# Fourier layers of a four-layer image kernel: the second image's residual rows move into the tile of the normalised image, results are made in place there, and the later layers take the images in the other order

## The chip, the cores and the metric

The kernel runs on the 8 cores of one Trainium2 chip, four cores to a die. Each core has TensorE (PE, with its weight loads listed as PEld), VectorE (DVE), ScalarE (ACT), GpSimd (POOL) and SyncE, whose queue (SPq in the rows) issues nearly all DMAs here. Every core computes 4 of the 32 images in full, and for the first layer's batch statistics it also goes over all 32. The metric is the device time of the slowest core in microseconds, as the median of the runs.

## The reference, cut to what matters

All is float32. `x` has the shape 32 x 192 x 64 x 64. Four layers follow each other, each a residual one on a group-normalised input:

```python
# --- layer 0 (conv_preact) ---
x = x + _L0_conv_ref(_gn(x), ...)   # depthwise + pointwise convolution, batch norm
# --- layer 1 (conv_preact) ---
x = x + _L1_conv_ref(_gn(x), ...)   # Fourier layer
# --- layer 2 (conv_preact) ---
x = x + _L2_conv_ref(_gn(x), ...)   # WKV recurrence over the 4096 tokens, both directions
# --- layer 3 (conv_preact) ---
x = x + _L3_conv_ref(_gn(x), ...)   # Fourier layer
```

A Fourier layer is, in its core:

```python
x1 = _c1x1(x, conv1_w)                                # 192 -> 48 channels
x_0, x_05, x_1 = (x1[:, :C0], x1[:, C0:C1 - C0], x1[:, C1 - C0:C1])
Fre = _frft2d(x_05.astype(C64), angle)                # fractional transform
mag, pha = (jnp.abs(Fre), jnp.angle(Fre))
...
ifrft = jnp.abs(_frft2d(Fre_out, -angle))
fre = jnp.fft.rfft2(x_1)                              # and a plain one
...
return _c1x1(jnp.concatenate([x_0o, ifrft, x_1o], axis=1), conv2_w)   # 48 -> 192
```

Layers 1 and 3 have the same form, and so the same code with other weights.

## The kernel before

**Tiling.** Two images of 192 channels make a pair of 384 rows, held as 3 tiles of 128 partitions (`TILES` = 3) by 4096 pixels: 6144 KB. A core owns two pairs. The code counts them with `i` = 0 and 1, and the title's "first" and "second image" are these pairs. One SBUF tile, `held` (128 x 3 x 4096), is handed from layer to layer. In the Fourier layers it is called `x`, in the WKV layer `xn`. The layers' outputs lie in HBM (`after` in the rows, `out` for the last).

**Layer 0** leaves its result for pair 0 in `held`. **A Fourier layer** (`fourier_layer`; tiles `f1_...` in layer 1, `f3_...` in layer 3, both `f_...` in the rows) normalises `x` in place, multiplies it down to 48 channels (`conv1`), and while it does so SyncE loads pair 1 into the same tile, piece by piece as the pieces of pair 0 are used up (L709). From the end of `conv1` of pair 1 nobody reads `x` again. Each pair goes through `forward`, `polar`, `mixing`, `inverse` and `final`. PE's order is forward(0), conv1(1), mixing(0), inverse(0), forward(1), final(0), mixing(1), inverse(1), final(1).

**final(i)** has 8 steps `j` of 512 pixels, each of three row tiles `t`, so 24 units `m`. PE transposes a piece of `cat_rows` (L996), ACT copies it to SBUF, PE multiplies it up to 192 channels into two PSUM banks per unit (L1008), and DVE adds bias and the layer's input with two SCALAR_TENSOR_TENSOR instructions (`results`, L1197). In layer 1 DVE also takes statistics of each finished unit for the next group norm (`see`, L1209, BATCH_NORM_STATS2). The four PSUM banks of `vec_ps` are a ring, so PE waits until DVE has read two banks before it writes two more. final(0) is woven into polar(1); final(1) runs alone at the layer's end.

**The input's rows for final** are read again from HBM, 768 KB for each step `j` (`load_again`, L689), and results are made in place in them. Pair 0 uses the two buffers of `again`. Pair 1 uses four: the two of `again`, and two in the tile `half_way`, which are free only once `inverse(1)` is through. With `visit(i, j)` naming buffer and round, SyncE does, strictly in program order:

```python
def final_traffic(i):
    ahead = 2 + 2 * i
    for j in range(ahead):
        load_again(i, j)
    for j in range(8):
        b, _ = visit(i, j)
        sp.wait_ge(vec_free, vec_ring.after(i, "final", 6 * (j + 1)))
        sp.dma_start(dst[...], again_at(b)).then_inc(stored[b], 16)
        if j + ahead < 8:
            load_again(i, j + ahead)
```

`load_again` waits for the store that last left the buffer, and `results` waits for the load when `t` is 0. Steps 4 to 7 of pair 1 therefore each need: results made, store landed, load landed.

**Hand-over.** Between `final_traffic(0)` and `final_traffic(1)` layer 1 loads its finished pair 0 back into `x` with one DMA of 6144 KB (L717), since the WKV layer (`wkv_layer`) takes pair 0 first and finds it there. The WKV layer likewise leaves its pair 0 for layer 3. All of the layers store their statistics by pair number (`raw_seen`, `gn.raw`). Each layer is a block of its own: the next one begins when all engines are through and SyncE has seen its stores land.

Of the kernel before, what the change touches and what calls it, by code (L numbers as in the profile page):

```python
# [13 lines left out]
TILES = 3  # L14
# [19 lines left out]
class GroupNorm:  # L34
# [4 lines left out]
    def __init__(self, nc, sb, sem, pairs):  # L39
# [475 lines left out]
def fourier_layer(nc, x, x_in, x_out, par, tag, raw_in, raw_out=None, pairs=PAIRS):  # L515
# [6 lines left out]

    G = 16
# [30 lines left out]
    with ExitStack() as ctx:  # L554
# [18 lines left out]
        gn = GroupNorm(nc, sb, sem, pairs)  # L573
# [30 lines left out]
        again_in = [sem(f"again_in{b}") for b in range(4)]  # L604
        stored = [sem(f"stored{b}") for b in range(4)]

        def visit(i, j):

            if i == 0:
                return j % 2, j // 2
            return j % 4, (4 if j % 4 < 2 else 0) + j // 4

        def again_at(b):
            if b < 2:
                return again[:, b]
            return halves[:, 1536 * (b - 2):1536 * (b - 1)].rearrange("p (t n) -> p t n", t=TILES)
# [52 lines left out]
        def _(sp):  # L672
# [18 lines left out]
            def final_traffic(i):  # L691
                ahead = 2 + 2 * i
                for j in range(ahead):
                    load_again(i, j)
                for j in range(8):
                    b, _ = visit(i, j)
                    sp.wait_ge(vec_free, vec_ring.after(i, "final", 6 * (j + 1)))
                    sp.dma_start(dst[i, :, :, 512 * j:512 * j + 512], again_at(b)).then_inc(stored[b], 16)
                    if j + ahead < 8:
                        load_again(i, j + ahead)  # L700
# [22 lines left out]
            for b in range(4):  # L723
                sp.wait_ge(stored[b], 16 * (visit(1, 4 + b)[1] + 1))
# [1413 lines left out]
```

## Time and profile before

| | |
|---|---|
| median of 3 runs | 2610.37 us (2610.13 to 2798.05) |
| profiled execution, slowest core | 2608.61 us |
| its span, first to last instruction (core 4) | 2606.8 us |
| spans of the 8 cores | 2590.5 to 2606.8 us |
| mean granted PE clock of core 4 | 0.921 |
| busy: PE, DVE, ACT, POOL | 83%, 78%, 63%, 15% |
| layer 1: first and last DMA of SyncE for its 768 KB steps | 1126.8 to 1431.6 us |
| layer 3: the same | 2298.4 to 2601.6 us |

Times within the span are microseconds from its start. A row of a timeline gives start, duration, engine, source line, operation, `out<-in`, shape, count, and in brackets the idle time just before it with what ended it. "DMA to landing" runs from the issue of a transfer to its semaphore. PEclk is the granted TensorE clock as a share of the full one: 1.00 is 2.4 GHz and 0.50 is 1.2 GHz. Two of the five sections of the page matter most here: the DMA issues by line, and the chain of work that ended last.

### The profile page before, as it was taken

What the parts mean: (1) busy time and instruction counts of PE and PEld (TensorE: products, weight loads), DVE (VectorE), ACT (ScalarE), POOL (GpSimd) and SP (SyncE); (2) the same over time, 40 slices, a digit from 0 to 9 for tenths busy, and PEclk for the clock granted to TensorE, in tenths of its full rate; (3) what the DMA queues carried; (4) which work ended last, traced back from release to release, by engine and by line L of the source; (5) the groups of instructions that cost most, each with busy time, mean ns of one, the idle gap of its engine ahead of it and who ended that gap; (6) DMA issues with size and microseconds to landing.
All of it is one profiled execution on the core that took longest, in us unless ns stands there. A gap on an engine that the chain in (4) does not pass through costs nothing. (4 is left out here: it accounts for less than half of the span.)

```text
span 2606.8 us, 64477 instructions; the slowest of 8 cores (2590.5 to 2606.8 us)
## 1 busy us (share of the span) xinstructions
PE 2162.2 (83%) x26828; PEld 1493.2 (57%) x26828; DVE 2029.1 (78%) x4439; ACT 1641.0 (63%) x2505; POOL 401.5 (15%) x915
## 2 busy tenths in 40 slices
PE   2899999999999999675665679878898978775765
PEld 2799999999999955375553332333332322175553
DVE  5999999999899536665666599999999997665554
ACT  4999999999999612144422476776767775434422
POOL 2444444444444200000000000000000000000000
PEclk9999999999999989897777799999999998887778
DMA  8777777777777523250255200103121216650235
GB/s 269 242 236 241 236 239 235 239 237 234 239 238 239 183 93 130 99 174 1 81 210 164 57 12 21 61 8 130 39 103 41 101 41 217 201 173 1 85 109 170
DMA packets 117314, 380.00 MB, mean 146 GB/s; under 512 B 10272, under 2 KB 23328, under 8 KB 114208
## 3 DMA queue, kind: packets, MB, share of 16 engines
q1 hardware_dynamic: 110112, 363.30, 42.8%
q10 hardware_dynamic: 6912, 12.59, 1.3%
q8 instruction: 212, 3.47, 0.6%
q14 instruction: 78, 0.64, 0.1%
HBM read 312.50 MB, written 63.36 MB: 144 GB/s over the span
## 5 line engine op out<-in xcount | busy, mean ns | idle before, releaser
L273 ACT ACTIVATE stat_patches<-stat_patches,stat_shift,stat_rstd 128x384 f32<-128x384 f32 x1024 | 635.3, 692 | 85.7 <-POOL stat_shift L259 85.7
L412 DVE BATCH_NORM_STATS2 stat_raw<-stat_patches 64x6 f32<-64x384 f32 x1024 | 489.3, 534 | 24.7 <-DMA stat_patches<-patches 24.5
L302 PE MATMUL stat_conv_ps<-stat_patches,held 128*64 128x64 f32 x12288 | 414.2, 224 | 6.5 <-ACT stat_patches L273 5.5
L302 PEld LDWEIGHTS stat_conv_ps<-stat_patches,held 128*64 128x64 f32 x12288 | 384.8, 139 | 11.7 <-ACT stat_patches L273 6.5
L319 PE MATMUL stat_gram_ps<-stat_y 128*128 128x129 f32 x2048 | 296.8, 288 | 0.0
L319 PEld LDWEIGHTS stat_gram_ps<-stat_y 128*128 128x128 f32 x2048 | 247.9, 191 | 17.4
L279 ACT ACTIVATE stat_y<-stat_conv_ps 128x384 f32<-128x384 f32 x256 | 218.0, 852 | 3.7 <-PE stat_conv_ps L302 3.7
L446 DVE COPY stat_y<-stat_conv_ps 128x384 f32<-128x384 f32 x256 | 211.3, 826 | 7.3 <-PE stat_conv_ps L302 7.3
L257 POOL TENSOR_TENSOR stat_rstd<-stat_var,stat_half 128x8 f32<-128x8 f32 x128 | 213.2, 1666 | 10.7
L1790 DVE TENSOR_TENSOR_SCAN wkv_past<-wkv_own,wkv_past,wkv_gap 128x512 f32<-128x512 f32 x168 | 214.5, 1277 | 0.0
L1692 PE MATMUL wkv_frac_ps<-wkv_past,wkv_past_diag 128*128 128x512 f32 x288 | 163.2, 649 | 60.1 <-DVE wkv_past L1790 60.0
L324 PE MATMUL stat_gram_ps<-stat_y 128*64 128x65 f32 x2048 | 173.9, 228 | 0.0
L323 PE MATMUL stat_gram_ps<-stat_y 128*64 128x64 f32 x2048 | 173.7, 228 | 0.0
L1008 PE MATMUL f_vec_ps<-f_planes,f_conv 64*64 64x256 f32 x768 | 87.4, 569 | 98.1 <-DVE f_again L1197 65.2
L323 PEld LDWEIGHTS stat_gram_ps<-stat_y 128*64 128x64 f32 x2048 | 138.4, 137 | 31.1
L1693 PE MATMUL wkv_frac_ps<-wkv_own,wkv_ident 128*128 128x512 f32 x288 | 154.2, 618 | 0.0
L1692 PEld LDWEIGHTS wkv_frac_ps<-wkv_past,wkv_past_diag 128*128 128x128 f32 x288 | 48.6, 195 | 161.4 <-DVE wkv_past L1790 121.9
L324 PEld LDWEIGHTS stat_gram_ps<-stat_y 128*64 128x64 f32 x2048 | 138.4, 137 | 0.0
L1758 DVE TENSOR_TENSOR_SCAN wkv_top<-wkv_col,wkv_top,wkv_kvg 128x512 f32<-128x512 f32 x96 | 123.3, 1285 | 8.0 <-ACT wkv_kvg L1482 7.8
L1492 ACT ACTIVATE wkv_own<-wkv_gap,wkv_col 128x512 f32<-128x512 f32 x96 | 69.2, 720 | 88.5 <-DVE wkv_gap L1764 87.4
L1504 ACT ACTIVATE wkv_ratio<-wkv_frac_ps 128x512 f32<-128x512 f32 x96 | 57.0, 593 | 104.7 <-PE wkv_frac_ps L1693 104.6
L74 POOL TENSOR_TENSOR f_gn_rstd<-f_gn_var,f_gn_half 128x3 f32<-128x3 f32 x4 | 3.4, 851 | 745.3 <-DVE f_gn_sq L87 745.3
(278 smaller groups left out, 4187.8 us busy)
## 6 DMA issues: line engine op xcount, KB each, us to landing
stat_patches<-patches SPq DMA_DIRECT2D x256, 768.0 KB, 4.7
f_again<-after SPq DMA_DIRECT2D x24, 768.0 KB, 5.8
held<-after SPq DMA_DIRECT2D x20, 768.0 KB, 8.5
after<-wkv_h ACTq DMA_DIRECT2D x48, 256.0 KB, 2.0
wkv_h_again<-after SPq DMA_DIRECT2D x16, 768.0 KB, 7.8
after<-f_again SPq DMA_DIRECT2D x12, 768.0 KB, 6.0
out<-f_again SPq DMA_DIRECT2D x12, 768.0 KB, 6.6
held<-L_toeplitz SPq DMA_DIRECT2D x1, 6144.0 KB, 24.8
```

What stands on the lines that cost most here:

```text
L257: pool.tensor_tensor(rstd[:, d % 2, :], var[:, :], half[:, :], ALU.pow).then_inc(scale_steps, 1)
L273: ins = act.activation(at, at, ACT.Relu, bias=shift[:, n // 2 % 2, k:k + 1], scale=rstd[:, n // 2 % 2, k:k + 1])
L279: act.activation(to, of, ACT.Copy).then_inc(read_act, 1)
L302: ins = pe.matmul(conv_ps[64 * image:64 * image + 64, b % BANKS, PATCHES * c:PATCHES * (c + 1)], toeplitz[:, CHUNK * (s % CHUNKS) + GROUP ...
L319: ins = pe.matmul(bank[:, 0:2 * B3 + 1], here[:, n, 0:2 * B3], here[:, n, B3:CH + 1], start=(n == 0), stop=(n == PATCHES - 1), skip_group_ ...
L323: pe.matmul(bank[0:64, CORNER:CORNER + B3], a, a, start=False, stop=(n == PATCHES - 1), skip_group_check=True)
L324: ins = pe.matmul(bank[64:128, CORNER:CORNER + B3 + 1], c, here[:, n, 2 * B3:CH + 1], start=False, stop=(n == PATCHES - 1), skip_group_che ...
L412: ins = dve.bn_stats(raw[:, s % 2, image * JOBS + g, :], patches[0:64, s % BUFFERS, image, GROUP * g:GROUP * (g + 1), :].rearrange("p c n ...
L446: dve.tensor_copy(to, of).then_inc(read_dve, 1)
L1692: pe.matmul(frac_ps[:, which, :], past_diag[:, t, :], past[:, d, which, :], start=True, stop=False)
L1693: pe.matmul(frac_ps[:, which, :], ident[:, :], own[:, u % 3, which, BODY[d]], start=False, stop=True)\
L1790: dve.tensor_tensor_scan(flip(d, past[:, d, which, :]), flip(d, own[:, u % 3, which, SHIFTED[d]]), flip(d, gap[:, u % 2, :]), past[:, d, w ...
```

## The change

The order in which a layer takes the pairs becomes a table: `order = (0, 1)` in layer 1, `(1, 0)` in the WKV layer and in layer 3. Where a layer addresses HBM rows or statistics it now uses `order[i]`; in what follows `i` is the position and not the pair's number.

In both Fourier layers the second pair's input rows are loaded into `x` (in two halves of 3072 KB each) as soon as the last `conv1` product has been made, `results` adds in place there, and the stores are made from there. `visit`, `again_at`, the two buffers in `half_way` and the 6144 KB load L717 are gone: layer 1 now ends with its second pair in `held`, which is the one that the WKV layer takes first. It leaves its first-taken pair, number 1, for layer 3.

```diff
-    def __init__(self, nc, sb, sem, pairs):
+    def __init__(self, nc, sb, sem, pairs, order):
+        self.order = order
...
-            ins = dve.bn_aggr(self.mv[:, t, :], self.raw[:, i, t, :, :])
+            ins = dve.bn_aggr(self.mv[:, t, :], self.raw[:, self.order[i], t, :, :])
...
+    order = (0, 1) if raw_out is not None else (1, 0)
...
-        again_in = [sem(f"again_in{b}") for b in range(4)]
+        again_in = [sem(f"again_in{b}") for b in range(2)]
+        back_in = [sem(f"back_in{half}") for half in range(2)]
         stored = [sem(f"stored{b}") for b in range(4)]
 
-        def visit(i, j):
-            if i == 0:
-                return j % 2, j // 2
-            return j % 4, (4 if j % 4 < 2 else 0) + j // 4
-
-        def again_at(b):
-            if b < 2:
-                return again[:, b]
-            return halves[:, 1536 * (b - 2):1536 * (b - 1)].rearrange("p (t n) -> p t n", t=TILES)
+        def rows_at(i, j):
+            return again[:, j % 2] if i == 0 else x[:, :, 512 * j:512 * j + 512]
...
-            def load_again(i, j):
-                b, before = visit(i, j)
-                sp.wait_ge(stored[b], 16 * before)
-                if b >= 2 and not before:
-                    sp.wait_ge(vec_made, vec_ring.end(i, "inverse"))
-                elif raw_out is not None and before:
-                    sp.wait_ge(out_seen, (8 * i + j + 1 - (4 if i and j >= 4 else 2)) * TILES)
-                sp.dma_start(again_at(b), src[i, :, :, 512 * j:512 * j + 512]).then_inc(again_in[b], 16)
...
+            def load_again(j):
+                sp.wait_ge(stored[j % 2], 16 * (j // 2))
+                if raw_out is not None and j >= 2:
+                    sp.wait_ge(out_seen, (j - 1) * TILES)
+                sp.dma_start(again[:, j % 2], src[order[0], :, :, 512 * j:512 * j + 512]).then_inc(again_in[j % 2], 16)
...
-            final_traffic(0)
-            if raw_out is not None:
-                sp.wait_ge(act_made, act_ring.end(pairs - 1, "conv1"))
-                for s in stored[:2]:
-                    sp.wait_ge(s, 4 * 16)
-                sp.dma_start(x[:, :, :], dst[0]).then_inc(handed_on, 16)
-            final_traffic(1)
+            load_again(0)
+            load_again(1)
+
+            sp.wait_ge(act_made, act_ring.end(pairs - 1, "conv1"))
+            for half in range(2):
+                piece = slice(2048 * half, 2048 * half + 2048)
+                sp.dma_start(x[:, :, piece], src[order[1], :, :, piece]).then_inc(back_in[half], 16)
+            for i in range(pairs):
+                for j in range(8):
+                    sp.wait_ge(vec_free, vec_ring.after(i, "final", 6 * (j + 1)))
+                    sp.dma_start(dst[order[i], :, :, 512 * j:512 * j + 512], rows_at(i, j)).then_inc(stored[2 * i + j % 2], 16)
+                    if i == 0 and j + 2 < 8:
+                        load_again(j + 2)
...
-                    b, before = visit(i, j)
-                    if t == 0:
-                        dve.wait_ge(again_in[b], 16 * (before + 1))
-                    rows = again_at(b)[:, t, :].rearrange("p (a k n) -> p k a n", a=4, k=2)
+                    if t == 0 and i == 0:
+                        dve.wait_ge(again_in[j % 2], 16 * (j // 2 + 1))
+                    elif t == 0:
+                        dve.wait_ge(back_in[j // 4], 16)
+                    rows = rows_at(i, j)[:, t, :].rearrange("p (a k n) -> p k a n", a=4, k=2)
```

In the WKV layer each edit has the same form, for example:

```diff
-                    sp.dma_start(xn[:, t, :], rows[i, :, t, :]).then_inc(x_in_s[t], 16)
+                    sp.dma_start(xn[:, t, :], rows[order[i], :, t, :]).then_inc(x_in_s[t], 16)
```

SyncE's queue in layer 1, first place: behind the loads of the second pair into `held` and the first two of `f_again`. `f_again` is the tile `again`, `after` an HBM tensor, and 128x3x512 a step of 768 KB. Before:

```order
L709 DMA held<-after 128x3x512 [waits f1_x_in3,f1_act_made]
L689 DMA f_again<-after 128x3x512 [waits f1_stored0]
L689 DMA f_again<-after 128x3x512 [waits f1_stored1]
L698 DMA after<-f_again 128x3x512 [waits f1_vec_free]
L689 DMA f_again<-after 128x3x512 [waits f1_out_seen,f1_stored0]
```

Now:

```order
L687 DMA held<-after 128x3x512 [waits f1_x_in3,f1_act_made]
L678 DMA f_again<-after 128x3x512 [waits f1_stored0]
L678 DMA f_again<-after 128x3x512 [waits f1_stored1]
L695 DMA held<-after 128x3x2048 [waits f1_act_made]
L695 DMA held<-after 128x3x2048
L699 DMA after<-f_again 128x3x512 [waits f1_vec_free]
L678 DMA f_again<-after 128x3x512 [waits f1_out_seen,f1_stored0]
```

Two DMAs of 3072 KB have come in, ahead of the first store of the first pair.

The same queue, second place: from the last stores of the first pair to the end of layer 1. Before:

```order
L698 DMA after<-f_again 128x3x512 [waits f1_vec_free] x2
L717 DMA held<-after 128x3x4096 [waits f1_stored1,f1_stored0,f1_act_made]
L689 DMA f_again<-after 128x3x512 [waits f1_out_seen,f1_stored0]
L689 DMA f_again<-after 128x3x512 [waits f1_out_seen,f1_stored1]
L689 DMA f_half_way<-after 128x3x512 [waits f1_vec_made,f1_stored2]
L689 DMA f_half_way<-after 128x3x512 [waits f1_vec_made,f1_stored3]
L698 DMA after<-f_again 128x3x512 [waits f1_vec_free]
L689 DMA f_again<-after 128x3x512 [waits f1_out_seen,f1_stored0]
L698 DMA after<-f_again 128x3x512 [waits f1_vec_free]
L689 DMA f_again<-after 128x3x512 [waits f1_out_seen,f1_stored1]
L698 DMA after<-f_half_way 128x3x512 [waits f1_vec_free]
L689 DMA f_half_way<-after 128x3x512 [waits f1_out_seen,f1_stored2]
```

Now:

```order
L699 DMA after<-f_again 128x3x512 [waits f1_vec_free] x2
L699 DMA after<-held 128x3x512 [waits f1_vec_free] x8
L704 DMA raw<-f_raw_seen 128x288 [waits f1_out_seen]
```

Nine loads have gone from this stretch (one of 6144 KB and eight of 768 KB), and the eight stores stand in a row, each waiting for DVE alone. In layer 3 the queue changes in the same way, except that L717 did not exist there.

## Rows read from the trace of the kernel before

**Rows 1.** Who kept L1197 (`results`) waiting in the whole span: us, times.

```profile
  DMA f_again<-after: 20.7, 10
  DMA f_half_way<-after: 18.2, 4
```

**Rows 2.** Timeline of DVE in layer 1, final of the second pair: start, us, work, [idle before].

```profile
1390.16 0.86 DVE L1197 SCALAR_TENSOR_TENSOR f_again<-f_vec_ps,f_out_bias,f_again 128x256 f32<-128x256 f32 x2
...
1406.75 0.86 DVE L1197 SCALAR_TENSOR_TENSOR f_again<-f_vec_ps,f_out_bias,f_again 128x256 f32<-128x256 f32 x2
...
1430.75 0.86 DVE L1197 SCALAR_TENSOR_TENSOR f_half_way<-f_vec_ps,f_out_bias,f_half_way 128x256 f32<-128x256 f32 x2
```

**Rows 3.** Timeline of SyncE's queue, end of layer 1 and start of the WKV layer.

```profile
1391.05 0.36 SPq L698 DMA_DIRECT2D after<-f_again  x1
1397.83 0.36 SPq L689 DMA_DIRECT2D f_again<-after  x1
...
1437.66 0.33 SPq L1373 DMA_DIRECT2D wkv_gn_raw<-raw  x1
```

**Rows 4.** Timeline of DVE in layer 3, final of the second pair.

```profile
2561.16 2.50 DVE L1197 SCALAR_TENSOR_TENSOR f_again<-f_vec_ps,f_out_bias,f_again 128x256 f32<-128x256 f32 x6 [5.15 <-PE f_vec_ps L1008]
...
2569.79 2.50 DVE L1197 SCALAR_TENSOR_TENSOR f_half_way<-f_vec_ps,f_out_bias,f_half_way 128x256 f32<-128x256 f32 x6 [0.37 <-PE f_vec_ps L1008]
...
2582.33 1.66 DVE L1197 SCALAR_TENSOR_TENSOR f_again<-f_vec_ps,f_out_bias,f_again 128x256 f32<-128x256 f32 x4 [5.19 <-DMA f_again<-after]
...
2600.73 0.88 DVE L1197 SCALAR_TENSOR_TENSOR f_half_way<-f_vec_ps,f_out_bias,f_half_way 128x256 f32<-128x256 f32 x2 [0.44 <-PE f_vec_ps L1008]
```

**Rows 5.** The chain that ended last, in order of time: start, us, what.

```profile
2564.04 0.89 DVE f_again L1197 x2
...
2564.97 0.66 PE f_vec_ps L1008 x8
2565.63 0.58 PE f_act_ps L996 x4
...
2583.26 1.14 PE f_vec_ps L1008 x8
...
2584.70 8.37 DMA out<-f_half_way
2593.08 5.52 DMA f_half_way<-after
```

**Rows 6.** Spans and mean granted clock by core.

```profile
core 4: 2606.8 us, clock 0.921
```

**Rows 7.** By stretch, PE alone: us, PE busy (instructions), PEclk, DMA share, GB/s.

```profile
1398.00:1400.00 2.00, 2.00 (x18) 0.50 0.54 67
...
2568.00:2570.00 2.00, 2.00 (x28) 1.00 0.21 23
```

**Rows 8.** By stretch: PE, PEld, DVE, ACT, POOL busy (instructions), PEclk, DMA share, GB/s.

```profile
1424.00:1433.00 9.00, 1.21 (x12) 0.30 (x8) 4.82 (x10) 0.00 (x0) 0.00 (x0) 0.50 0.97 356
2584.00:2592.00 8.00, 3.79 (x28) 1.81 (x28) 2.24 (x6) 0.60 (x1) 0.00 (x0) 0.50 0.71 195
```

**Rows 9.** DMA queues and issues from 1330 to 1358: packets, MB, share; then us to landing.

```profile
q8 instruction: 1, 0.02, 0.4%
...
held<-after SPq DMA_DIRECT2D x1, 6144.0 KB, 22.0
```

**Rows 10.** Timeline of ACT: first copy of `mixing`, first and second pair of layer 1.

```profile
1200.78 0.60 ACT L750 ACTIVATE f_spatial_in<-f_act_ps 128x512 f32<-128x512 f32 x1 [2.63 <-PE f_act_ps L923]
...
1330.35 0.60 ACT L750 ACTIVATE f_spatial_in<-f_act_ps 128x512 f32<-128x512 f32 x1 [8.48 <-PE f_act_ps L923]
```

**Rows 11.** Timeline of DVE: last step of `inverse`, first and second pair of layer 1.

```profile
1252.02 1.21 DVE L1187 TENSOR_TENSOR f_planes<-f_planes 128x1024 f32<-128x1024 f32 x1
...
1381.63 1.20 DVE L1187 TENSOR_TENSOR f_planes<-f_planes 128x1024 f32<-128x1024 f32 x1
```

**Rows 12.** PE's instructions of L882 (`conv1`) in a stretch of layer 1, second pair included.

```profile
L882 PE MATMUL f_act_ps<-f_conv,held x228: 222/222/270, 1129.9 to 1176.3; 128*64 128x64 f32 x114
```

More of the change, by code:

```diff
@@ L571, in fourier_layer @@
         spatial_in = sb("spatial_in", [P, NB, P + 2])
-        gn = GroupNorm(nc, sb, sem, pairs)
+        gn = GroupNorm(nc, sb, sem, pairs, order)
         trans = sb("trans", [P, 5, 2, 256])
@@ L708, in _ @@
                 piece = slice(512 * j, 512 * j + 512)
[L709 to L718 removed]
+                sp.dma_start(x[:, :, piece], src[order[1], :, :, piece]).then_inc(x_in_s[j % 4], 16)
+            load_again(0)
[10 more added lines that the diff above has]
+                        load_again(j + 2)
             if raw_out is not None:
@@ L1208, in see @@
                 dve.wait_ge(vec_free, vec_ring.after(i, "final", 2 * m + 2))
-                dve.bn_stats(raw_seen[:, i, t, j, :], again_at(visit(i, j)[0])[:, t, :]).then_inc(out_seen, 1)
+                dve.bn_stats(raw_seen[:, order[i], t, j, :], rows_at(i, j)[:, t, :]).then_inc(out_seen, 1)
             RESULT_STEPS = (0, 0, 3, 6, 9, 12, 15, 18, 21, 24)
@@ L1230, in wkv_layer @@
 def wkv_layer(nc, xn, x_in, x_out, par, raw_in, raw_out, pairs=PAIRS):
+    order = (1, 0)
     T = 512
@@ L1330, in wkv_layer @@
         LNG, LNB, WD, U, OB, DECAY, MINUS_DECAY, BONUS, PAST = range(9)
-        gn = GroupNorm(nc, sb, sem, pairs)
+        gn = GroupNorm(nc, sb, sem, pairs, order)
         ones = sb("ones", [P, 3, P])
@@ L1396, in load_h @@
                     sp.wait_ge(out_made, i * BLOCKS + 3 * (b - 1))
-                sp.dma_start(h_again[:, b % 2, :, :], out_rows[i, :, :, piece(b)]).then_inc(h_again_in[b % 2], 16)
+                sp.dma_start(h_again[:, b % 2, :, :], out_rows[order[i], :, :, piece(b)]).then_inc(h_again_in[b % 2], 16)
             def load_x_again(i, b):
@@ L1403, in load_x_again @@
                     sp.wait_ge(out_seen, (i * STEPS + b) * TILES)
-                sp.dma_start(x_at(i, b), rows[i, :, :, piece(b)]).then_inc(x_again_in[b % 2], 16)
+                sp.dma_start(x_at(i, b), rows[order[i], :, :, piece(b)]).then_inc(x_again_in[b % 2], 16)
             def store_result(i, b):
                 sp.wait_ge(out_ready, i * BLOCKS + 3 * (b + 1))
-                sp.dma_start(out_rows[i, :, :, piece(b)], x_at(i, b)).then_inc(stored, 16)
+                sp.dma_start(out_rows[order[i], :, :, piece(b)], x_at(i, b)).then_inc(stored, 16)
             def final_traffic(i):
@@ L1433, in last_traffic @@
                         part = slice((STEPS // 2 + b) * T, (STEPS // 2 + b + 1) * T)
-                        sp.dma_start(xn[:, :, part], out_rows[0, :, :, part]).then_inc(handed_on, 16)
+                        sp.dma_start(xn[:, :, part], out_rows[order[0], :, :, part]).then_inc(handed_on, 16)
             for i in range(pairs - 1):
@@ L1442, in _ @@
             early = slice(0, TOKENS // 2)
-            sp.dma_start(xn[:, :, early], out_rows[0, :, :, early]).then_inc(handed_on, 16)
+            sp.dma_start(xn[:, :, early], out_rows[order[0], :, :, early]).then_inc(handed_on, 16)
             last_traffic(pairs - 1)
@@ L1520, in store_h @@
                 act.wait_ge(gated, i * BLOCKS + seconds(u + 1))
-                act.dma_start(out_rows[i, :, t, c * T:(c + 1) * T], h[:, n, :]).then_inc(h_stored[n], 16)
+                act.dma_start(out_rows[order[i], :, t, c * T:(c + 1) * T], h[:, n, :]).then_inc(h_stored[n], 16)
             def final(i, v):
@@ L1840, in final_result @@
                 dve.wait_ge(out_ready, i * BLOCKS + m + 1)
-                dve.bn_stats(raw_seen[:, i, t, b, :], x_at(i, b)[:, t, :]).then_inc(out_seen, 1)
+                dve.bn_stats(raw_seen[:, order[i], t, b, :], x_at(i, b)[:, t, :]).then_inc(out_seen, 1)
             def final(i, v):
```

15 lines of the change are left out of this document (2 added, 13 removed).

## The prediction

> **What bounds the kernel now.** Three views were read. First, the waits by line: who keeps DVE waiting at `results` (L1197). The reader is to see that DMA loads of the rows do so for 20.7 + 18.2 = 38.9 us over the whole kernel [rows 1]. Those of the first pair lie in final(0), where DVE has polar(1) to do as well and whose queue the change leaves alone; the rest lie at the end of the two Fourier layers, where no other work is left. Second, the timelines of DVE there. In layer 1 unit 2 of the second pair begins at 1390.16 and unit 14 at 1406.75, one every 1.3825 us. At that pace unit 23 would begin at 1419.19; it begins at 1430.75 [rows 2]. In layer 3 the steps of six instructions begin at 2561.16 (step 0) and 2569.79 (step 3), one every 2.877 us, and a step lasts 2.50 us. At that pace step 7 would begin at 2581.30 and end at 2583.80; DVE ends at 2600.73 + 0.88 = 2601.61 [rows 4]. Third, the chain that ended last, which shows why: a store of 8.37 us, then the load into the same buffer of 5.52 us, and only then two DVE instructions [rows 5]. So in both layers four buffers feed the first four steps at the engines' own pace, and steps 4 to 7 go at the pace of store plus load. These two stretches are bound by the round trip of a 768 KB piece and neither by DVE nor by PE.
>
> **The change part by part.** *Layer 1, the results.* The rows of the second pair are now in `x` long before, and no load stands between two stores. What is left is DVE's own pace. It is 11.56 us earlier at unit 23 (1430.75 - 1419.19) [rows 2]. DVE sets that pace: two results and one statistic per unit, and PE waits for it.
>
> *Layer 1, what follows.* The next layer's first DMA stands at 1437.66 [rows 3], 6.05 us after the last result (1430.75 + 0.86 = 1431.61) [rows 2]. In between lie the store of step 7 and that of the statistics. The store now leaves at about 1420.1, 4.15 us (three units) after the one of step 6. How long it takes to land: the one store that had the queue to itself, at 1391.05, was landed by 1397.83, so it took up to 6.78 us [rows 3], and the longest took 8.37 [rows 5]. Before, step 7's store had to be landed within those 6.05 us. So the tail is longer by nothing to 8.37 - 6.05 = 2.3 us; I take 0.6, nearer to the lone store. Gain in layer 1: 11.0 us, between 9.3 and 11.6.
>
> *Layer 3, the results.* DVE ends at 2583.80 in place of 2601.61, 17.8 us earlier [rows 4]. This holds at the full clock: a step is a loop of DVE 0.89, PE 0.66, PE 0.58, PE another eight matmuls of 0.66, 2.8 us in all [rows 5], and the granted clock there is 1.00 [rows 7].
>
> *Layer 3, the last store.* The span ends at 2606.8 [rows 6], 5.2 us after the last result. Now the stores leave every 2.877 us, which asks for 786 KB / 2.877 us = 273 GB/s. The stretch from 1424 to 1433, nearly all stores, moved 356 GB/s [rows 8], so I expect no backlog, but the store before the last is still in flight. The tail lies between 5.2 and 8.37; I take 6.2, near the low end since no load is mixed in. Gain in layer 3: 16.8 us, between 14.6 and 17.8. The Trainium skill (DMA: Bandwidth & Descriptors, Anatomy of one DMA) puts a transfer at a fixed 2 us, most of it the write receipt, plus bytes over 436 GB/s: 3.8 us for 768 KB. That rule was fitted on another issuing path; by it the tail would be 3.8 us and the gain 19.2. This case's rows do not agree (6.78 and 8.37 us), and the sum goes by them.
>
> *The back loads.* The second pair's rows are loaded in two DMAs right after its last `conv1` product, which in layer 1 starts at 1176.3 [rows 12]. SyncE now waits for that product ahead of all stores of the first pair, and nothing else is queued behind the wait but those stores. They follow `mixing` and `inverse` of the first pair, whose last DVE step is at 1252.02 [rows 11], so the wait costs nothing. 6144 KB took 22.0 us [rows 9]: landed at about 1200. The cover is 1252 - 1200, over 50 us; should it run out, the load would be late only for final(1), about 180 us on (1388 against 1200). Whether such a load slows the engines beside it, the old L717 tells: it ran from 1335 to 1357, in the second pair's `mixing`. From ACT's first copy to the last step of `inverse` the second pair took 1381.63 - 1330.35 = 51.28 us, the first, with no such load, 1252.02 - 1200.78 = 51.24 [rows 10, 11]. Cost: 0.04 us, so nothing.
>
> *L717 and the orders.* The 6144 KB load that goes was hidden by that same comparison: gain 0. What was loaded for the second pair as eight pieces is now two: the bytes are the same. In the WKV layer, and in the layer norms, the same instructions run on the other pair: 0. The statistics go to and come from another slice: 0. The semaphores: fewer waits on SyncE, whose time is only on the path in the stretches above.
>
> *Sum.* 11.0 + 16.8 = 27.8 us, between 9.3 + 14.6 = 23.9 and 11.6 + 17.8 = 29.4. Against the profiled execution, 2608.6 - 27.8 = 2580.8. The median of the runs, 2610.4, is 1.8 us above that execution, so the forecast for the median is 2582.6 us, 1.1% less. All cores run the same stages at the same lengths, so I expect the slowest to gain as core 4 does.
>
> **The rivals.**
>
> *PE's clock drops in layer 3's last steps, and PE becomes the bound.* In layer 1, without any stall, the granted clock fell to 0.50 (1.2 GHz) from 1398 to 1400 [rows 7]; DVE's pace held, because PE has slack there. In layer 3 PE stands in the loop: eight matmuls take 1.14 us at that level and 0.66 at the full one [rows 5]. PE's 1.90 us of a step would become 3.28, so 1.4 us a step, 5.6 over steps 4 to 7. Against it: from step 0 on PE is busier here than in layer 1, and the drop before came only after PE had stood still for a load. Result: 2588.2 us.
>
> *The stores back up.* If eight stores moved no faster than the 195 GB/s of the stretch from 2584 to 2592 [rows 8], 6.29 MB from 2563.7 on would take 32.3 us, and with a landing of 2 us more the span would end near 2598: 8.8 us gained in place of 16.8, so 2590.6 us. Against it: that rate was limited by waiting, and 356 GB/s were seen. The Trainium skill (HBM Reference, Specifications) gives each of two streaming cores 358 GB/s, and the 356 agrees with that; by it there would be no backlog either.
>
> *Layer 1's gain is lost at the layer's end*, because something other than results and stores releases the WKV layer. Only layer 3's gain is left: 2593.6 us. Nothing in the rows is known that could do it.
>
> *Slower: program code fetched behind the back load.* The engines' code comes over the same DMA engines. The back load is a new 22 us of full traffic in layer 1 and in layer 3, beside `polar` and `mixing` of the first pair. If an engine on the path needed a fetch at the start of it and the fetch waited the load out, that would cost up to 22 us in each, 44 in all: 2610.4 - 27.8 + 44 = 2626.6. It decides from 27.8 / 44 = 63% of the load waited out. Against it: between 1330 and 1358, beside the old 6144 KB load, one code packet moved [rows 9] and the stage did not become longer [rows 10, 11]. The Trainium skill (DMA: Bandwidth & Descriptors, Queues, rings and completion order) says that a DMA engine goes round-robin between queues at packet boundaries, by which a fetch would wait for packets and not for the load; the trace agrees.
>
> *The change does not do what it says:* the second pair still waits, since its rows come late. They would have to be 180 us late. Result: 2610.4.
>
> **How the numbers follow.** Chances: as forecast (2577 to 2587) 0.83; clock 0.06; stores 0.04; layer 1's end 0.02; code fetch 0.03; no effect 0.02. The predicted time is that of the first: 2582.6. The range takes in the bounds of the sum (2581.0 to 2586.5), six microseconds below for the spread between executions (2608.6 and 2610.4 of the same kernel) and for small waits not priced here, and reaches up over clock, stores and layer 1's end: 2575 to 2594. About 2% (52 us) is what a measurement of this kernel can tell from no change. None of the cases but a mishap in the measurement reaches that far: faster 0.02, same 0.96, slower 0.02.
>
> **What would show each step right or wrong.** In the profile after: no wait of L1197 for a DMA in final(1) of either layer; in layer 1 24 units at 1.38 us, in layer 3 eight steps at 2.88 us; from the last result to the next layer's first DMA 6 to 8 us, to the end of the span 5 to 8; the back loads landing some 22 us after `conv1`; 51 us from ACT's first copy to the last step of `inverse` for both pairs. PEclk below 1.00 and steps of 4.3 us in layer 3 would speak for the first rival, stores that take longer one after the other for the second, a longer `mixing` of the first pair for the fourth. The prediction is wrong if a stage ahead of the two ends has grown, or if one of them is as long as it was.

## The result, and the profile after

The changed kernel takes 2579.7 us (median of 4 runs) against 2610.55 us of the kernel before: 30.9 us less, a ratio of 0.9883 with a 95% interval of 0.9863 to 0.9902. The prediction was 2582.6 us. (Single executions of the kernel before and of several kernels below came out several per cent longer, with a lower clock on one die; the ratios leave those out.)

The slowest core of the profiled execution is now core 1 and no longer core 4. So the table gives the length of each stretch as the median over the eight cores, worked out from the timelines of DVE and SyncE. "final(1)" runs from the first result of the second pair to the last, and "tail" from there to the next layer's first DMA (layer 1) or to the end of the span (layer 3).

| stretch, us | before | after | difference |
|---|---|---|---|
| layer 0 | 1104.5 | 1103.1 | -1.4 |
| layer 1 up to final(1) | 281.2 | 282.8 | +1.7 |
| layer 1, final(1) | 42.75 | 32.18 | -10.6 |
| layer 1, tail | 5.20 | 4.39 | -0.8 |
| WKV layer | 838.6 | 837.7 | -1.0 |
| layer 3 up to final(1) | 279.5 | 280.4 | +0.8 |
| layer 3, final(1) | 39.45 | 23.00 | -16.5 |
| layer 3, tail | 5.22 | 4.13 | -1.1 |

The four rows of the two layer ends sum to -28.9 us. The four long stretches differ by up to 1.7 us with both signs, and their cores differ among themselves by far more: layer 0 takes 1099.5 us on core 3 and 1112.5 on core 5 of this one execution, which is why another core is last. Of these stretches nothing can be read to 2 us.

The waits of `results` (now L1181) over the whole span of core 1, which answer to [rows 1]:

```profile
  PE f_vec_ps L991: 16.0, 16
  DMA f_again<-after: 8.5, 6
```

The 38.9 us of waiting for loads were those of core 4, which has 6.6 now; on core 1, the slowest core now, 8.5 are left. All that is left belongs to `f_again`, the first pair's buffers.

The timeline of DVE in layer 1, which answers to [rows 2]:

```profile
1391.41 0.86 DVE L1181 SCALAR_TENSOR_TENSOR held<-f_vec_ps,f_out_bias,held 128x256 f32<-128x256 f32 x2
...
1420.31 0.88 DVE L1181 SCALAR_TENSOR_TENSOR held<-f_vec_ps,f_out_bias,held 128x256 f32<-128x256 f32 x2
```

These are units 2 and 23: (1420.31 - 1391.41) / 21 = 1.376 us each, to the end. In [rows 2] the first units had 1.38 us as well, and the same 21 units took 40.6 us where they now take 28.9.

SyncE's queue at the same place, which answers to [rows 3]. A row of several DMAs gives the time from the first to the last issue:

```profile
1177.53 1.52 SPq L695 DMA_DIRECT2D held<-after  x2
...
1392.30 29.28 SPq L699 DMA_DIRECT2D after<-held  x8
1422.41 0.33 SPq L704 DMA_DIRECT2D raw<-f_raw_seen  x1
1425.53 0.33 SPq L1358 DMA_DIRECT2D wkv_gn_raw<-raw  x1
```

The two back loads are issued at 1177.5, with the end of `conv1`. The eight stores have no load between them. The next layer's first DMA stands 4.3 us after the last result (1420.31 + 0.88 = 1421.19), against 6.05 on core 4 before.

The DMA rows for the back loads, from 1175 to 1215 on core 1:

```profile
q8 instruction: 2, 0.03, 0.4%
...
held<-after SPq DMA_DIRECT2D x2, 3072.0 KB, 17.9
```

The 17.9 us are the median of the two, and so neither of them: the first half landed 13.6 us after its issue, the second 22.2 us after it.

The last `conv1` product, which answers to [rows 12], then the first copy of `mixing` and the last step of `inverse`, which answer to [rows 10, 11]:

```profile
L865 PE MATMUL f_act_ps<-f_conv,held x256: 222/222/317, 1120.9 to 1177.3; 128*64 128x64 f32 x128
```

```profile
1201.79 0.60 ACT L733 ACTIVATE f_spatial_in<-f_act_ps 128x512 f32<-128x512 f32 x1 [2.63 <-PE f_act_ps L906]
```

```profile
1253.26 1.21 DVE L1170 TENSOR_TENSOR f_planes<-f_planes 128x1024 f32<-128x1024 f32 x1
```

The transfers are through at about 1200, before `mixing` begins. So the stretch that lies beside them is the one from the last `conv1` product to ACT's first copy: 24.5 us here (1177.3 to 1201.79) and 24.5 before (1176.3 to 1200.78, [rows 10, 12]). Counted to the end of the last product it is 24.29 us in both kernels, in both layers, in the median over the cores. The stage that follows takes 51.47 us. Nothing was paid for the back loads.

The timeline of DVE in layer 3, which answers to [rows 4]:

```profile
2550.22 1.66 DVE L1181 SCALAR_TENSOR_TENSOR held<-f_vec_ps,f_out_bias,held 128x256 f32<-128x256 f32 x4 [5.14 <-PE f_vec_ps L991]
2552.32 0.88 DVE L1181 SCALAR_TENSOR_TENSOR held<-f_vec_ps,f_out_bias,held 128x256 f32<-128x256 f32 x2 [0.44 <-PE f_vec_ps L991]
2553.57 2.50 DVE L1181 SCALAR_TENSOR_TENSOR held<-f_vec_ps,f_out_bias,held 128x256 f32<-128x256 f32 x6 [0.37 <-PE f_vec_ps L991]
...
2565.07 2.50 DVE L1181 SCALAR_TENSOR_TENSOR held<-f_vec_ps,f_out_bias,held 128x256 f32<-128x256 f32 x6 [0.37 <-PE f_vec_ps L991]
2567.94 5.07 DVE L1181 SCALAR_TENSOR_TENSOR held<-f_vec_ps,f_out_bias,held 128x256 f32<-128x256 f32 x12 [0.37 <-PE f_vec_ps L991]
```

Steps 1 to 5 begin 2.875 us apart (2553.57 to 2565.07 in four steps), and the only waits in them are the 0.37 us for PE that step 3 of [rows 4] had too. Step 0 took 3.35 us. PE's clock by stretch says why (columns as in [rows 8]):

```profile
2549.00:2552.00 3.00, 2.81 (x25) 1.08 (x24) 1.66 (x4) 0.60 (x1) 0.00 (x0) 0.50 0.00 0
2552.00:2555.00 3.00, 2.41 (x32) 1.04 (x28) 2.31 (x6) 0.60 (x1) 0.00 (x0) 0.96 0.30 115
...
2564.00:2567.00 3.00, 2.42 (x32) 1.17 (x30) 2.63 (x7) 0.60 (x1) 0.00 (x0) 1.00 0.76 281
```

PE had stood still behind ACT and starts at a granted clock of 0.50 (1.2 GHz). Then it stays at 1.00 (2.4 GHz), and the eight stores draw 270 to 285 GB/s all the way, as 273 was worked out.

The chain that ended last no longer holds a load. One step of it in layer 3, which answers to [rows 5]:

```profile
2565.07 0.89 DVE held L1181 x2
2565.95 0.04 issue
2566.00 0.66 PE f_vec_ps L991 x8
2566.66 0.59 PE f_act_ps L979 x4
2567.25 0.66 PE f_vec_ps L991 x8
```

### The profile page after: what moved, and what is told of

The parts are those of the page before. It is cut to its first block and busy times, and to the rows that moved or that the text cites. A ratio compares the mean times of both kernels' runs of the same rounds, so it can differ in the third digit from the quotient of the medians.

```text
span 2577.0 us, 64453 instructions; the slowest of 8 cores (2560.2 to 2577.0 us)
## 1 busy us (share of the span) xinstructions
PE 2160.0 (84%) x26828; PEld 1492.9 (58%) x26828; DVE 2027.6 (79%) x4439; ACT 1645.1 (64%) x2505; POOL 399.9 (16%) x915
## 5 line engine op out<-in xcount | busy, mean ns | idle before, releaser
L303 PEld LDWEIGHTS stat_conv_ps<-stat_patches,held 128*64 128x64 f32 x12288 | 384.6, 139 | 13.9 <-ACT stat_patches L274 5.9
L320 PEld LDWEIGHTS stat_gram_ps<-stat_y 128*128 128x128 f32 x2048 | 247.8, 191 | 17.5 <-issue 0.2
L258 POOL TENSOR_TENSOR stat_rstd<-stat_var,stat_half 128x8 f32<-128x8 f32 x128 | 212.9, 1663 | 10.7
```

What stands on the lines that cost most here:

```text
L258: pool.tensor_tensor(rstd[:, d % 2, :], var[:, :], half[:, :], ALU.pow).then_inc(scale_steps, 1)
L303: ins = pe.matmul(conv_ps[64 * image:64 * image + 64, b % BANKS, PATCHES * c:PATCHES * (c + 1)], toeplitz[:, CHUNK * (s % CHUNKS) + GROUP ...
L320: ins = pe.matmul(bank[:, 0:2 * B3 + 1], here[:, n, 0:2 * B3], here[:, n, B3:CH + 1], start=(n == 0), stop=(n == PATCHES - 1), skip_group_ ...
```

## The experiments

The theory: what was saved is the round trip of a 768 KB piece (store, then load into the same buffer) in steps 4 to 7 of the second pair, in each Fourier layer for itself; hand-over load, order of the pairs and back loads cost and give nothing. The rivals were the traffic of L717, the order, and, once the tails had come out shorter than before, the layout of the rows in `x`. All stretches below are medians over the cores of the profiled execution, made as in the table above; times and ratios are against the kernel before. An interval on a ratio reaches some 5 to 12 us to each side, so what a version is worth to 2 us is read from the stretches and not from its time.

**Layer 3 alone.** Layer 1 keeps the old code, and all layers take pair 0 first.

```diff
-    order = (0, 1) if raw_out is not None else (1, 0)
+    order = (0, 1)                                    # layer 3, and the WKV layer likewise
...
-        fourier_layer(nc, held, after[0], after[1], par["L1"], "f1_", raw[0], raw[1])
+        fourier_layer_as_before(nc, held, after[0], after[1], par["L1"], "f1_", raw[0], raw[1])
```

> Layer 3 alone works in place; layer 1 is as before (four buffers and the 6144 KB load L717) and all layers take pair 0 first. Theory (the gain is the round trip of store and load in steps 4 to 7 of the second pair, in each layer for itself): layer 3's final of the second pair goes from 39.5 us (median of the cores) to 23.0 and its tail from 5.2 to about 4.1; layer 1 keeps 42.8 and 5.2. Time about 17 to 18 us below before, ratio 0.993. Rival (a good part comes from the hand-over load or the order of the pairs): the gain here is clearly under 15 us though both stages of layer 3 are as short as in the changed kernel.

Measured: 2592.75 us against 2610.29, ratio 0.9923 (0.9895 to 0.9950), 17.5 us less. Layer 3's final(1) took 22.9 us and its tail 4.0; layer 1 kept 42.4 and 5.4. The rival falls: in the stretches (39.45 to 22.9 and 5.2 to 4.0) the layer gives its 17 to 18 us without a change of the hand-over and without the new order. On its slowest core, core 3, the second pair's results waited for no load; those of `f_again` are the first pair's:

```profile
  PE f_vec_ps L991: 11.3, 16
  DMA f_again<-after: 8.7, 5
```

**Layer 1 alone.** The order is that of the changed kernel, layer 3 has the four buffers again.

```diff
-        fourier_layer(nc, held, after[2], out, par["L3"], "f3_", raw[2])
+        fourier_layer_as_before(nc, held, after[2], out, par["L3"], "f3_", raw[2])   # with order (1, 0)
```

> Layer 1 alone works in place and gives its second pair on (the order of the pairs as in the changed kernel, L717 gone); layer 3 has the four buffers as before. Theory: layer 1's final goes from 42.8 to 32.2 us and its tail from 5.2 to 4.4, layer 3 keeps 39.5 and 5.2; about 11 us below before, ratio 0.996. Rival (hand-over load or order matter by themselves): more than 15 us gained, with the surplus in a stage outside layer 1's final, such as the stretch before it or the WKV layer.

Measured: 2598.15 us, ratio 0.9938 (0.9906 to 0.9971), 12.1 us less. Layer 1: 32.2 and 4.4; layer 3: 39.2 and 5.2; the WKV layer 838.7 and the stretch before final(1) 281.4, as before. So order and missing L717 show no gain of their own in any of these stretches, and the two layers' gains add: 17.5 + 12.1 = 29.6 of 30.9 us, well within the intervals. No run changed the order alone.

**The hand-over's traffic put back.** Both layers load 6144 KB where L717 stood, into buffers that nobody uses then; nobody reads it.

```diff
+                if i == 0:
+                    for s in stored[:2]:
+                        sp.wait_ge(s, 4 * 16)
+                    if raw_out is not None:
+                        sp.wait_ge(out_seen, 8 * TILES)
+                    for n in range(8):
+                        if n >= 2:
+                            sp.wait_ge(spare_in[n % 2], 16 * (n // 2))
+                        sp.dma_start(again[:, n % 2], src[order[0], :, :, 512 * n:512 * n + 512]).then_inc(spare_in[n % 2], 16)
```

> The changed kernel with 6144 KB of loads (eight of 768 KB, into the two free buffers of the first pair, nobody reads them) put where L717 stood, between the two finals, in both layers. Theory (a load there is hidden): every stage as in the changed kernel, the stretch from the last step of inverse back to the first copy of mixing 51.2 us, time within 2 us of it, ratio 0.988. Rival (the traffic of L717 cost time): that stretch or another grows by some us in each layer, up to 22 us each.

Measured: 2580.11 us, ratio 0.9877 (0.9851 to 0.9904), like the changed kernel. The stretch from ACT's first copy to the last step of `inverse` took, for the second pair, 51.1 us in layer 1 and 51.9 in layer 3 (changed kernel: 51.9 and 51.5; before: 51.6 and 51.5). SyncE's queue on core 6:

```profile
1339.69 20.21 SPq L711 DMA_DIRECT2D f_again<-after  x8
1395.63 29.35 SPq L700 DMA_DIRECT2D after<-held  x8
```

The load is there and the stores behind it keep their pace. A load in this place is hidden, so L717's removal is worth nothing that these stretches show.

**Back loads without their cover.** They are issued only when PE is through with `inverse` of the second pair.

```diff
-            sp.wait_ge(act_made, act_ring.end(pairs - 1, "conv1"))
+            def load_back():
+                sp.wait_ge(vec_made, vec_ring.end(pairs - 1, "inverse"))
+                for half in range(2):
...
             for i in range(pairs):
+                if i:
+                    load_back()
```

> The changed kernel with the two back loads of 3072 KB issued only when PE is through with inverse of the second pair, so their cover of 180 us is gone. Theory: the first half lands 13 to 15 us after its issue, the first result could start 7 us after it, so final(1) starts 6 to 8 us later in each layer; the second half lands by about 22 us and is needed 7 + 11.5 us (layer 3) or 7 + 16.5 us (layer 1) in, so it costs a few more in layer 3 only. Together 14 to 20 us slower than the changed kernel, ratio to before 0.994 to 0.996. Rival (where the load stands does not matter, as it only has to be one large load and not eight round trips): as the changed kernel.

Measured: 2590.78 us, ratio 0.9917 (0.9890 to 0.9944): 11.1 us slower than the changed kernel, where 14 to 20 had been expected. From the last step of `inverse` to the first result it was 11.7 us in layer 1 and 10.7 in layer 3, where it is 6.35; final(1) itself grew by 0.5 and 1.0 us. That is 5.3 + 0.5 + 4.3 + 1.0 = 11.1 (that it meets the difference of the times so closely is luck, given their intervals). The direction is that of the theory, the size was overestimated. On core 4 in layer 3 the wait was 11.7 us in one piece, of which 5.1 would have gone to PE anyway, and no second wait for a load stands there, so the second half was in time:

```profile
  DMA held<-after: 11.7, 1
  PE f_vec_ps L995: 3.8, 8
```

final(1) of layer 3 grew for another reason: PE had stood still longer, its granted clock was 0.50 from 2549 to 2564 on this core, and step 0 took 4.27 us where it takes 3.3 to 3.8 in the changed kernel. So the place matters. In-place results with a late load give back a third of the gain.

**Where the rows lie.** In layer 3 the second pair's rows lie piece by piece, as they did in the old buffers.

```diff
+            if raw_out is None:
+                return x_pieces[:, j]
             return x[:, :, 512 * j:512 * j + 512]
...
+        x_pieces = x[:, :, :].rearrange("p t n -> p (t n)").rearrange("p (j t n) -> p j t n", j=8, t=TILES)
```

> The changed kernel, but in layer 3 the second pair's rows lie in the tile piece by piece, so that a store's source is one run of 6 KB in each partition, as it was in the buffers of before, and not three of 2 KB that are 16 KB apart; they come back in eight loads. No load stands beside the stores, as in the changed kernel. Theory (a store lands in 3.7 us now and not in 5 to 8 since no load shares the DMA engines with it, and the layout is nothing to it): stores of layer 3's second pair 3.7 us to landing, the tail after the last result 4.1 us. Rival (the layout does it): 5 us and more to landing, and a tail of 5.2 as before.

Measured in one execution (2577.51 us): the tail 4.0 us (4.1 in the changed kernel), 22.9 us for final(1), and these stores on core 0:

```profile
L709 SPq DMA_DIRECT2D out<-held x8: 372/372/373, 2551.5 to 2571.8; - x8
DMA to landing us min/median/max: 3.4/3.6/4.7
```

The layout is nothing to it. This rival falls.

**Loads beside the stores.** Four loads of 768 KB behind the stores of steps 0 to 3. No engine waits for their data; SyncE waits for two of them before it loads into the same buffer again.

```diff
+                if i:
+                    for s in stored[:2]:
+                        sp.wait_ge(s, 4 * 16)
...
+                    if i == 1 and j < 4:
+                        if j >= 2:
+                            sp.wait_ge(spare_in[j % 2], 16)
+                        sp.dma_start(again[:, j % 2], src[order[1], :, :, 512 * j:512 * j + 512]).then_inc(spare_in[j % 2], 16)
```

> The changed kernel with four loads of 768 KB into the two free buffers of the first pair, issued behind the stores of steps 0 to 3 of the second pair in both layers; nobody reads them. Theory: the stores that have such a load beside them take 5 to 8 us to landing as before, DVE's pace stays (32.2 and 23.0 us for the 24 units) since nothing waits for them, and the tail stays at 4.1 to 4.4, since the last loads have landed by then. Rival (stores are quick because of where they lie): 3.7 us to landing for all. If loads slowed the results by themselves, final(1) would grow by microseconds.

Measured in one execution (2585.42 us): final(1) 32.1 and 23.0 us as expected, so loads as such do not slow the results. But the tail in layer 3 was 11.4 us and not 4.1 to 4.4; here the expectation missed. Layer 1, where the same twelve pieces spread over 29 us, kept 4.4. The stores of layer 3's end, core 1, first of the changed kernel and then of this one:

```profile
L699 SPq DMA_DIRECT2D out<-held x8: 372/372/373, 2553.2 to 2573.0; - x8
DMA to landing us min/median/max: 3.5/3.7/5.1
```

```profile
L703 SPq DMA_DIRECT2D out<-held x8: 372/372/681, 2553.6 to 2573.7; - x8
DMA to landing us min/median/max: 5.4/9.6/10.6
```

Both kernels issue the same eight stores in 20 us, and the stores take 5.4 to 10.6 us where 5 to 8 were expected. Over all cores the median in layer 3 is 10.4 us, from 3.8. The DMA row of this kernel, from 2540 to 2600 in 40 slices of 1.5 us, shows how much moved:

```profile
GB/s 0 0 0 0 0 11 0 0 0 123 285 169 244 343 281 343 403 350 384 391 292 354 407 406 411 408 403 284 29 0 0 0 0 0 0 0 0 0 0 0
```

Twelve pieces need 9.4 MB in the 20 us in which the stores are issued, 470 GB/s, and no slice moves more than 411. What is left over after DVE is through, the tail pays. In the kernel before, the same pile stood at the end in small: SyncE was held up by its own waits for landed stores, then issued a load and three stores within two microseconds (2593.08 to 2594.55), and the last store, issued at 2601.6, came behind them. Its queue and its stretches at the end, core 4:

```profile
2593.08 0.36 SPq L689 DMA_DIRECT2D f_half_way<-after  x1
2593.49 1.02 SPq L698 DMA_DIRECT2D out<-f_again  x2
2594.55 7.45 SPq L698 DMA_DIRECT2D out<-f_half_way  x2
```

```profile
2596.00:2598.00 2.00, 0.00 (x0) 0.00 (x0) 0.00 (x0) 0.00 (x0) 0.00 (x0) 1.00 1.01 363
2598.00:2600.00 2.00, 0.44 (x4) 0.30 (x8) 1.37 (x4) 0.00 (x0) 0.00 (x0) 0.63 1.05 409
2600.00:2602.00 2.00, 0.69 (x8) 0.00 (x0) 1.17 (x3) 0.00 (x0) 0.00 (x0) 0.50 1.05 409
2602.00:2604.00 2.00, 0.00 (x0) 0.00 (x0) 0.00 (x0) 0.00 (x0) 0.00 (x0) 0.50 1.05 407
```

The rows show the DMA engines at 407 to 409 GB/s, about the 411 of the row above, when the last store came. It took 4.7 us to landing, where the last store of the changed kernel takes 3.6 (medians over the cores), and that fits a tail of 5.2 us against 4.1 now. That it was this pile and nothing else is argued from these rows; no run took the pile alone away.

**A smaller last store.** The last store of the second pair goes tile by tile.

```diff
+                    if i == 1 and j == 7:
+                        for t in range(TILES):
+                            sp.wait_ge(vec_free, vec_ring.after(i, "final", 6 * j + 2 * t + 2))
+                            sp.dma_start(dst[order[i], :, t, 512 * j:512 * j + 512], rows_at(i, j)[:, t]).then_inc(stored[3], 16)
+                        continue
```

> The changed kernel with the last store of the second pair, in both layers, as three of 256 KB, each issued as soon as its two result instructions are done. Theory (the tail is the fixed part of a store plus its bytes, now at about 4.1 us for 768 KB): the tail becomes 2.5 to 3.3 us, about 1 us gained in layer 3 and as much or less in layer 1, where the statistics' store stands behind it. Rival (the tail is the same fixed time for any size): stays at 4.1.

Measured: tails of 3.6 us in both layers, from 4.4 and 4.1: 1.3 us in all, less than expected. In layer 3 a store of 256 KB still took about 3 us. In layer 1 the last of the three landed in 2.0 to 3.2 us, 2.5 in the median over the cores. In the time the gain can't be seen: 2578.73 us, ratio 0.9884 (0.9855 to 0.9914). The DMA issues of core 5 in layer 3, from 2565 to 2577:

```profile
out<-held SPq DMA_DIRECT2D x3, 768.0 KB, 3.5
out<-held SPq DMA_DIRECT2D x3, 256.0 KB, 3.2
```

**The same round trip in the first pair.** The waits left in the changed kernel are those of `f_again`: two buffers, loaded again only when the store has landed. A third buffer fits.

```diff
-        again = sb("again", [P, 2, TILES, 512])
+        again = sb("again", [P, 3, TILES, 512])
...
-                    if i == 0 and j + 2 < 8:
-                        load_again(j + 2)
+                    if i == 0 and j + 3 < 8:
+                        load_again(j + 3)
```

> The changed kernel with a third buffer of 768 KB for the first pair's rows, loaded three steps ahead. The first pair still waits 8 to 10 us in all for its loads (both layers together). Theory (it is the same round trip, woven into polar of the second pair, where DVE is the busiest engine): these waits go and the stretch from layer start to the second pair's final becomes 3 to 4.5 us shorter in each layer, some 7 us in all, ratio to before 0.985 to 0.986. Rival (polar waits for ACT in turn, so the time only moves to another wait): under 2 us.

Measured: 2570.03 us, ratio 0.9839 (0.9822 to 0.9857), 9.7 us below the changed kernel. The stretch before final(1) went from 282.8 to 280.6 us in layer 1 and from 280.4 to 272.4 in layer 3. The waits of the first pair's `results` on core 4, both layers together, first in the changed kernel, then here:

```profile
  DMA f_again<-after: 6.6, 5
  PE f_vec_ps L991: 3.1, 7
```

```profile
  PE f_vec_ps L992: 2.6, 6
```

The waits are gone, and the time with them. That the two layers share it 2 to 8 and not evenly was not expected. The timeline puts 5.6 of the 6.6 us of core 4 into layer 3. A likely reason, not tested, is that DVE takes no statistics between the results there and so comes sooner for the next rows. Over the cores the waits of the changed kernel were 6.1 to 10.5 us, 8.4 in the median, and the two stretches together gave 10.2; what the other 2 are is open. In layer 3 the whole gain lies between the last step of `inverse` of the first pair and the first copy of `mixing` of the second, which went from 76.8 to 68.9 us: that is `polar` of the second pair, into which these results are woven.

**Both together.** The third buffer and the last store by tile in one kernel.

```diff
+        again = sb("again", [P, 3, TILES, 512])
...
+                    if i == 1 and j == 7:
+                        for t in range(TILES):
+                            sp.wait_ge(vec_free, vec_ring.after(i, "final", 6 * j + 2 * t + 2))
+                            sp.dma_start(dst[order[i], :, t, 512 * j:512 * j + 512], rows_at(i, j)[:, t]).then_inc(stored[3], 16)
```

> Both versions that helped together: the changed kernel with the third buffer for the first pair's rows and with the last store of the second pair as three of 256 KB. Theory (they act in different stretches, so they add): the stretches ahead of final(1) as with three buffers alone (280.6 and 272.4 us in the median of the cores, from 282.8 and 280.4), the tails as with the split store alone (3.6 and 3.6 us, from 4.4 and 4.1), 11 to 12 us less than the changed kernel, ratio to before 0.983 to 0.984. Rival: the 8 us that three buffers gained in layer 3 against 2 in layer 1 are chance, and the stretch is back at 275 or more here.

Measured: 2570.94 us, ratio 0.9829 (0.9782 to 0.9875). The stretches are 280.6 and 272.1 us and the tails 3.6 and 3.5, so the 8 us of layer 3 came again and are no chance. Against three buffers alone this is no difference that the time shows, and the 11 to 12 us expected below the changed kernel were 8.8 by the medians. Both versions beat the kernel before. Three buffers alone also beat the changed kernel beyond both intervals (0.9822 to 0.9857 against 0.9863 to 0.9902); the interval of both together is wider and reaches into that of the changed kernel.

## Why the prediction was right, and where it was off

*What bounds the kernel.* Right in what mattered for the sum: the rows of steps 4 to 7 came late, and without that the eight steps go at the pace that the first steps had in [rows 2, 4], 1.376 and 2.875 us where 1.3825 and 2.877 were read off. The first two experiments show it for each layer by itself.

The pace of steps 4 to 7 was named wrongly. "The pace of store plus load" would be 13.9 us a step (8.37 + 5.52) for one buffer. The last two steps of layer 3 begin 8.0 us apart on core 4, and from step 5 on 7.3 to 8.4 us apart on every core:

```profile
2590.64 1.66 DVE L1197 SCALAR_TENSOR_TENSOR f_half_way<-f_vec_ps,f_out_bias,f_half_way 128x256 f32<-128x256 f32 x4 [5.33 <-DMA f_half_way<-after]
2598.63 1.66 DVE L1197 SCALAR_TENSOR_TENSOR f_half_way<-f_vec_ps,f_out_bias,f_half_way 128x256 f32<-128x256 f32 x4 [5.02 <-DMA f_half_way<-after]
```

```profile
2568.64 0.36 SPq L689 DMA_DIRECT2D f_again<-after  x1
2569.04 0.49 SPq L698 DMA_DIRECT2D out<-f_again  x1
2576.54 0.36 SPq L689 DMA_DIRECT2D f_again<-after  x1
2576.94 0.49 SPq L698 DMA_DIRECT2D out<-f_half_way  x1
2584.30 0.36 SPq L689 DMA_DIRECT2D f_half_way<-after  x1
2584.70 0.49 SPq L698 DMA_DIRECT2D out<-f_half_way  x1
```

That is the landing of one store. `load_again(i, j + 4)` reuses the buffer that step `j` has just left, so SyncE, strictly in program order, waits for the store of step `j` to land before it issues the next store, though the results for that one have long been made (those of step 2 at 2569.41, its store at 2576.94). The load is added once and is not part of the pace. The change removes both the round trip and this order, so the sum did not suffer. No run kept the four buffers and changed only the order of the queue, so how much of the two layers' gain a different order would have given by itself is open.

*Layer 1, the results* (11.56 us forecast): 43.63 to 32.24 on core 4, 11.4 us; 10.6 in the median over the cores. Right for the core that was read.

*Layer 3, the results* (17.8 us): 40.45 to 22.87 on core 4, 17.6 us; 16.5 in the median. Right for that core, clock included. Core 4, as the slowest, had among the longest waits, and the prediction took its gain for that of all cores: in the median the two terms together were 27.1 us and not 29.4.

*The two tails.* This is the term that was mis-sized, with its sign. The prediction had layer 1's store land later by 0.6 us and layer 3's tail grow from 5.2 to 6.2, with nothing below 5.2 in its range. Measured over the cores they shrank, from 5.20 to 4.39 and from 5.22 to 4.13: 1.9 us gained in place of 1.6 lost, 3.5 us between them. That is not by itself what separates 27.8 from the measured 30.9: 27.8 + 3.5, less the 2.3 us by which the results' terms were too high in the median, is 29.0, the sum of the four rows of the table, and some 2 us are left to the long stretches and the spread. That the errors partly cancelled is luck. The fault was the choice of rows. The 8.37 us of [rows 5] had a load beside it. The 6.78 us of [rows 3] were taken for the rule of a store alone, and are not: the first such store of layer 3 had landed by 4.95 us (2563.69 to 2568.64) on the same core, and stores alone take 3.6 to 3.8 us now in the median. The first store of layer 1's final(1) is slower than that in the changed kernel too, 4.9 to 5.9 us; why is open. And the tail of before was taken for that of a lone store, while the DMA engines were at 407 to 409 GB/s in its stretches; that this company is the reason is argued and not shown by a run. The range of a term may not end at the value of today when today's case has company that goes away. The figure of the Trainium skill (DMA: Bandwidth & Descriptors, Anatomy of one DMA), fixed 2 us plus bytes over 436 GB/s, gives 3.8 us for 768 KB; the 3.7 us measured agree with it, and it was nearer than the rows that the sum preferred. For 256 KB it gives 2.6 us, and the stores by tile took 3.2 on core 5 in layer 3; the last one of layer 1 took 2.5 in the median.

*The back loads.* Right: hidden, and all landed 22.2 us after issue where 22 were forecast. The comparison that the prediction drew on, `mixing` with and without L717 beside it, is of another stage than the one they run beside; that one is the 24.29 us above, unchanged. Moving them late cost 11.1 us.

*L717 and the orders* (0): right, as far as the stretches of the second and third experiment tell.

*The rivals.* The clock was at 0.50 in the first step only. That step takes 3.3 to 3.8 us now and took 3.4 to 3.6 on six of the eight cores before; on cores 4 and 7 it was 2.9. No backlog formed at 273 GB/s; it does form at 470, as the loads beside the stores showed. The 356 GB/s of [rows 8], which the prediction set beside the share per core in the Trainium skill (HBM Reference, Specifications), are no ceiling: a core moved 407 to 411 here. Layer 1's gain went through to the WKV layer. Of waiting for code nothing is seen: two instruction packets moved beside the back loads of core 1 (as beside the old L717, where the trace has one in q14 besides that of [rows 9]), and the 24.29 us beside them did not grow.

## What to carry to other kernels

Where results are made in place in a buffer that has to be stored and then loaded again, count the round trip (here 7.5 to 8.4 us of store and 5.5 to 5.8 of load) against the pace of the engines (2.9 us a piece). Then read the queue in program order: if it waits for one store to land before it issues the next, the pace is one landing a step (8 us here) once the loads made in advance are used up. Here four buffers fed four steps and starved the rest, and a tile that had fallen idle and takes all the rows ended the matter. The same count, applied to the other loop of the same code, was worth another 9.7 us for one buffer more. Price a transfer by rows that have the company which it will have after the change, and none that goes.

## What the runs showed of the hardware that was not expected

A store of 768 KB lands in 3.8 us (median over the cores of layer 3, single ones 3.4 to 5.2) when only such stores, 2.9 us apart, are under way, and in 10.4 us with four loads of the same size among them. One of 256 KB took 3.2 us on core 5, a third of the bytes for most of the time; in layer 1 the last of three took 2.0 to 3.2. No slice of 1.5 us between 2540 and 2600 moved more than 411 GB/s on core 1, and a stream that asks for 470 is paid for at the end, by 7 us here, though no instruction waits for any of it.
